# Macaron block on eight cores: r of the first feed-forward's blocks 2 to 7 from seven products instead of eight

**Trace summary.** How to read it: one execution, slowest core, us unless ns; L and a number is a source line. 1 busy time by engine, 2 the same in 40 slices (tenths; PEclk the granted TensorE clock), 3 DMA queues, 4 the chain that set the end, 5 groups by cost and what they waited for, 6 DMA issues and landing times.

```text
span 1393.7 us, 22224 instructions; the slowest of 8 cores (1390.5 to 1393.7 us)
## 1 busy us (share of the span) xinstructions
PE 1356.3 (97%) x6653; PEld 657.6 (47%) x6784; DVE 809.5 (58%) x1558; ACT 622.4 (45%) x1081; POOL 303.2 (22%) x420
## 2 busy tenths in 40 slices
PE   4999999999999999999999999999999999999998
PEld 2444444444444444444444444444444446655654
DVE  5767888862455314433442525344755887788874
ACT  4636555544233324231332333323333647777774
POOL 5065555444400000000110101111322400000000
PEclk9999999999999999999999999999999999999999
DMA  9876666436760001443443434365667955555633
GB/s 203 163 182 153 165 177 144 143 82 138 162 109 1 1 0 28 96 118 72 120 91 68 121 97 101 92 153 120 172 132 184 215 103 93 84 81 84 115 54 74
DMA packets 201205, 156.51 MB, mean 112 GB/s; under 512 B 169968, under 2 KB 169968, under 8 KB 201088
## 3 DMA queue, kind: packets, MB, share of 16 engines
q1 hardware_dynamic: 175312, 76.31, 26.6%
q0 software_dynamic: 25312, 78.66, 25.2%
q10 hardware_dynamic: 464, 0.11, 0.0%
HBM read 76.65 MB, written 58.75 MB: 97 GB/s over the span
## 4 chain that ended last, share of the span: by engine, by line
PE 89%; DVE 5%; issue 2%; DMA 1%; ACT 1%; POOL 1%; SPq 0%; DVEq 0%; POOLq 0%; ACTq 0%
PE ps L950 16%; PE ps L971 15%; PE ps L1066 11%; PE ps L776 8%; PE ps L938 8%; PE ps L763 8%; PE ps L769 7%; PE ps L926 6%; PE ps L1049 5%; PE ps L884 4%; DMA xs<-x 1%; PE ps L894 1%; DVE xr L1105 1%; DVE bn L1077 1%; DVE xk L1105 1%
## 5 line engine op out<-in xcount | busy, mean ns | idle before, releaser
L950 PE MATMUL ps<-K,Q 128*128 128x512 bf16 (+3 forms) x1133 | 232.1, 361 | 1.0
L971 PE MATMUL ps<-V,pT 128*128 128x512 bf16 x1031 | 231.3, 379 | 1.3
L1781 ACT ACTIVATE pc<-ps,nmax 128x512 bf16<-128x512 f32 (+1 forms) x144 | 93.7, 651 | 272.6 <-DVE nmax L1347 187.1
L950 PEld LDWEIGHTS ps<-K,Q 128*128 128x128 bf16 x1152 | 110.6, 98 | 122.1 <-issue 0.2
L971 PEld LDWEIGHTS ps<-V,pT 128*128 128x128 bf16 x1056 | 102.4, 98 | 120.7
L1373 DVE SCALAR_TENSOR_TENSOR x<-ps,linv,x 128x1024 f32<-128x1024 f32 x32 | 41.0, 1283 | 195.8 <-PE ps L971 195.3
L763 PE MATMUL ps<-xk,wk 128*128 128x512 bf16 x628 | 142.1, 382 | 5.3 <-DVE xk L1105 3.8
L1344 DVE TENSOR_REDUCE cmax<-ps 128x1 f32<-128x512 f32 (+1 forms) x144 | 93.0, 646 | 86.5 <-PE ps L950 78.0
L776 PE MATMUL ps<-wv,relu 128*128 128x512 bf16 x611 | 137.1, 379 | 2.8 <-DVE r L1203 1.6
L769 PE MATMUL ps<-wr,xr 128*128 128x512 bf16 x564 | 126.1, 379 | 0.6
L610 POOL TENSOR_TENSOR rstd<-ve,half 128x1 f32<-128x1 f32 x96 | 69.0, 719 | 239.7 <-DVE ve L1081 238.2
(11 more groups left out here) (159 smaller groups left out, 1868.0 us busy)
## 6 DMA issues: line engine op xcount, KB each, us to landing
xs<-x SPq DMA_DIRECT2D x32, 512.0 KB, 4.9
S_x<-xs POOLq DMA_DIRECT2D x32, 512.0 KB, 3.4
x<-S_x SPq DMA_DIRECT2D x32, 512.0 KB, 4.5
out<-x POOLq DMA_DIRECT2D x32, 512.0 KB, 4.8
out<-r POOLq DMA_DIRECT2D x30, 512.0 KB, 7.6
S_n<-xn POOLq DMA_DIRECT2D x32, 256.0 KB, 6.3
wk<-wk POOLq DMA_DIRECT2D x16, 256.0 KB, 7.8
wr<-wr POOLq DMA_DIRECT2D x16, 256.0 KB, 10.1
```

The lines of the kernel that those rows point to most:

```text
L950: t = e.matmul(bank(p)[:, 0:w], q3[:, k, 128 * (i % 4):128 * (i % 4) + 128], K[:, c, k, 0:w], start=(k == 0), stop=(k == 7 and c < len(wid ...
L971: t = e.matmul(bank(p + h), c3(pT[g % RING], 128)[:, j, :], V[:, 4 * c + j, 512 * h:512 * h + 512], start=(a == 0 and j == 0), stop=(a == ...
L1781: e.activation(pc[g % RING][:, 0:w], bank(b)[:, 0:w], AF.Exp, bias=nmax[s][:, c:c + 1], scale=0.03125, accum_out=csum[s][:, c:c + 1]).then ...
```

**Timings so far.**

| | us |
|---|---|
| median of 3 runs | 1396.22 |
| lowest of 3 runs | 1395.79 |
| the profiled execution | 1395.25 |
| its span on the slowest core | 1393.7 |
| spans of the eight cores | 1390.5 to 1393.7 |
| PE busy in the span | 1356.3 (97%) |
| DVE busy | 809.5 (58%) |
| ACT busy | 622.4 (45%) |
| POOL busy | 303.2 (22%) |

**Task.**

```python
def ffn(x):                                  # per sequence, x is (4096, 1024)
    x_prev = concatenate([zeros, x[:-1]])
    xr = mu_r * x + (1 - mu_r) * x_prev
    xk = mu_k * x + (1 - mu_k) * x_prev
    r = sigmoid(xr @ W_r.T)
    k = square(relu(xk @ W_k.T))
    return r * (k @ W_v.T)

x = x + 0.5 * ffn(layernorm(x))              # first feed-forward
x = x + attention(layernorm(x))              # one causal softmax over all 1024 channels:
                                             # q, k, v, then w_o
x = x + 0.5 * ffn(layernorm(x))              # second feed-forward
```

**Patch.** For blocks 2 to 7, r is formed by the Strassen-Winograd scheme: for each of two halves (q = 0, 1), products 1 to 7, each of four matmuls of 512 columns, so 56 instead of 64 matmuls. k and v stay plain. The order of TensorE in a block is given by `first_order`. The sums of the weight `wr` are formed once, by `dve_weight_sums1`, the sums of `xr` once in each block, by `dve_sums2`. ScalarE copies product 1 into the PSUM bank of product 2, copies products 6 and 7 into the r buffers, and VectorE adds products 3 and 5 to them. There are four r buffers instead of two. The mixes of the next block are no longer one fused operation for each chunk, but a scaling and an addition: `dve_scaled` and `act_scaled` multiply by mu, `dve_onto_shifted` adds the shifted rows. The order of normalizing, loading and gating in a block is new on all engines. To make room for the sums, the turned blocks 2 to 7 of `K` are not turned when a tile is normalized: the tile is stored to a DRAM tensor `S_n2`, and `sp_block` turns a whole block of 512 rows out of it, block 2 inside block 7, blocks 3 to 7 behind it. In block 9, r tiles 2 and 3 use the buffers `x_last`, which wait for other events than before.

```diff
--- before.py
+++ after.py
@@ -115,6 +115,18 @@
 
 
 ORDER2 = second_order()
+
+
+def first_order(n):
+
+
+    return ([("k", n, oc) for oc in range(7)] + [("r", n, 0, 1), ("r", n, 0, 5), ("k", n, 7)]
+            + [("r", n, 0, p) for p in (6, 2, 7)] + [("r", n, 1, 1), ("r", n, 1, 5), ("r", n, 0, 4), ("r", n, 1, 6)]
+            + [("r", n, 0, 3), ("r", n, 1, 2), ("r", n, 1, 7), ("v", n, 0), ("r", n, 1, 4), ("r", n, 1, 3)]
+            + [("v", n, m) for m in (1, 2, 3)])
+
+
+HOLD = 2
 BLK = list(range(NB)) + list(range(NB - 1, -1, -1))
 
 
@@ -194,8 +206,14 @@
         if n > NB:
             continue
         if 2 <= n < NB:
-            for oc in range(8):
-                put(("k", n, oc), late[oc])
+            for key in first_order(n):
+                if len(key) == 4:
+                    put(("W",) + key, {1: 4, 6: 4, 7: 4, 4: 4, 2: 6, 5: 0, 3: 0}[key[3]] + key[2])
+                elif key[0] == "k":
+                    put(key, late[key[2]])
+                else:
+                    put(key, (2, 6, 4, 0)[key[2]], 2)
+            continue
         if n == 0:
             for what in "rv":
                 for m in range(4):
...
     S_n3 = nc.dram_tensor("S_n3", [PAD + T, D], BF16, kind="Internal").ap()
     id_d = nc.inline_tensor(np.eye(128, dtype=ml_dtypes.bfloat16), "id_d").ap()
     mask_d = nc.inline_tensor(np.triu(np.full((128, 128), NEG), 1).astype(ml_dtypes.bfloat16), "mask_d").ap()
@@ -275,6 +294,8 @@
         "r": [at(f"r1_{k}", 1024, F32, aR2 + 32768 + 4096 * k) for k in range(2)],
     }
     r_first = [at(f"r0_{k}", 1024, F32, aK + 40960 + 4096 * k) for k in range(2)]
+    F1["tr"] = at("tr1", 8192, BF16, aK + 24576).ap().rearrange("p (t c d) -> p t c d", t=4, c=4)
+    F1["sr"] = at("sr1", 4096, BF16, aK + 16384).ap().rearrange("p (t c s) -> p t c s", t=4, c=4)
     xk_second = at("xk1_1", 4096, BF16, aK + 8192)
     relu_first = at("relu0", 4096, BF16, aK + 16384)
...
+    def sigmoids_before(n):
+
+        return 4 * (n - 2) if n < NB else 24 + 4 * (n - NB - 1)
 
     def r_buf(n, m):
+        if n == NB + 1 and m >= 2:
+            return x_last[m]
         if n >= NB:
             return F2["r"][m]
-        return r_first[m - 2] if n == 0 and m >= 2 else ff(n)["r"][m % 2]
+        if n == 0 or n > 1:
+            return r_first[m - 2] if m >= 2 else F1["r"][m]
+        return F1["r"][m % 2]
+
+    def sr_tr(what, n):
+        return (F1["sr"], F1["tr"]) if n < NB else (s2[what], t2[what])
 
     pr = [nc.alloc_psum_tensor(f"ps{k}", [128, 1024], F32) for k in range(4)]
...
@@ -462,23 +512,39 @@
 
     def sp_keys(e, t):
         e.wait_ge(nrm_done[1], t + 1)
...
             wait_full(e, ("k", 1, 7))
...
-                wait_emptied(e, ("v", 0, m))
-            e.wait_ge(add_done, 4)
-        elif t // 4 == 6:
+        e.dma_start_transpose(out=K[:, t // 4, :, 128 * (t % 4):128 * (t % 4) + 128],
+                              in_=n2_buf(t)[:]).then_inc(kT_ld[t % 2], 16)
+
+    def sp_block(e, b):
+
+        for k in range(2):
+            e.wait_ge(n2_st[k], 16 * (NT // 2 - 4) if b > 5 else 16 * (2 * b - 2))
+        if b == HOLD:
+            wait_full(e, ("W", "r", NB - 1, 1, 3))
+        elif b == 5:
+            e.wait_ge(add_done, NT)
+        elif b == 6:
             for k in (22, 23):
                 e.wait_ge(x1_st[k % XS], 16 * (k // XS + 1))
-        elif t // 4 == 7:
-            wait_full(e, ("r", 6, 3))
-        e.dma_start_transpose(out=K[:, t // 4, :, 128 * (t % 4):128 * (t % 4) + 128],
...
@@ -979,8 +1067,15 @@
         for m in range(4):
             pe_turn(e, m)
         pe_start(e)
-        for n in range(1, NB):
-            pe_ffn(e, n)
+        pe_ffn(e, 1)
+        for n in range(2, NB):
+            for key in first_order(n):
+                if len(key) == 4:
+                    pe_product2(e, *key)
+                elif key[0] == "k":
+                    pe_k(e, n, key[2])
+                else:
+                    pe_v(e, n, key[2])
         pe_fold(e, "M", gv, go, g_ld["v"], g_ld["o"])
         for q, p in VORDER:
             if q == "V":
...
@@ -1206,6 +1310,7 @@
         dve_start(e)
         for t in range(8, 12):
             dve_stats1(e, t)
+        dve_weight_sums1(e)
         dve_gate(e, 0, 0)
         dve_gate(e, 0, 1)
         dve_stats2(e, 0)
@@ -1228,27 +1333,38 @@
         dve_stats2(e, 5)
         dve_stats1(e, 15)
         for n in range(2, NB):
+            more = n + 1 < NB
             dve_gate(e, n - 1, 3)
+            if n > 2:
+                dve_onto_shifted(e, n, "xr", 0)
+                dve_onto_shifted(e, n, "xr", 1)
+                dve_edge(e, n)
+                dve_stats2(e, 4 * n - 3)
+            dve_sums2(e, "r", n)
             dve_stats2(e, 4 * n - 2)
+            dve_stats1(e, 4 * n + 8)
             dve_stats2(e, 4 * n - 1)
-            dve_stats1(e, 4 * n + 8)
+            if more:
+                dve_diff_all(e, n + 1)
+                dve_scaled(e, n + 1)
+            dve_combine(e, "r", n, 0, 5)
+            if more:
+                dve_onto_shifted(e, n + 1, "xk", 0)
             dve_stats1(e, 4 * n + 9)
-            if n + 1 < NB:
-                dve_diff_all(e, n + 1)
-                dve_xk(e, n + 1, 0, 8)
-                dve_xr(e, n + 1, 0, 5)
+            dve_combine(e, "r", n, 0, 3)
+            if more:
+                dve_onto_shifted(e, n + 1, "xk", 1)
+            dve_combine(e, "r", n, 1, 5)
+            dve_stats1(e, 4 * n + 10)
             dve_gate(e, n, 0)
-            if n + 1 < NB:
-                dve_xr(e, n + 1, 5, 8)
+            dve_combine(e, "r", n, 1, 3)
             dve_gate(e, n, 1)
-            if n + 1 < NB:
-                dve_edge(e, n + 1)
-            for m in range(2):
-                dve_stats2(e, 4 * n + m)
-                dve_stats1(e, 4 * n + 10 + m)
+            dve_stats2(e, 4 * n)
+            dve_stats1(e, 4 * n + 11)
             dve_gate(e, n, 2)
         dve_gate(e, NB - 1, 3)
         dve_fold(e, "M", M, 1, 4)
+        dve_stats2(e, NT - 3)
         dve_stats2(e, NT - 2)
         dve_stats2(e, NT - 1)
         dve_fold(e, "M", M, 5, 8)
...
@@ -1266,6 +1382,20 @@
         dve_values(e)
         dve_fold(e, "A", A, 1, 16)
 
+    def dve_weight_sums1(e):
+
+        e.wait_ge(edge_done, 2)
+        e.wait_ge(wr_ld, 128)
+        w = c3(F1["wr"], 1024)
+        b11, b12, b21, b22 = w[:, 0:4, 0:512], w[:, 0:4, 512:1024], w[:, 4:8, 0:512], w[:, 4:8, 512:1024]
+        t1, t2_, t3, t4 = (F1["tr"][:, k] for k in range(4))
+        e.tensor_sub(t1, b12, b11).then_inc(t_done, 1)
+        e.tensor_sub(t3, b22, b12).then_inc(t_done, 1)
+        e.wait_ge(t_done, 1)
+        e.tensor_sub(t2_, b22, t1).then_inc(t_done, 1)
+        e.wait_ge(t_done, 3)
+        e.tensor_sub(t4, b21, t2_).then_inc(t_done, 1)
+
     def dve_weight_sums(e, stage, c):
 
         m4 = c3(M, 1024)
...
@@ -1487,20 +1616,22 @@
 
     def dve_scaled(e, n):
 
-        e.wait_ge(d_done, NB + 9 + 2 * (n - NB - 2))
-        if n == NB + 2:
+        if n > NB:
+            e.wait_ge(d_done, NB + 9 + 2 * (n - NB - 2))
+        if n < NB or n == NB + 2:
             wait_full(e, ("k", n - 1, 7))
         else:
             wait_full(e, ("W", "k", n - 1, 1, 3))
         for c in range(8):
-            e.tensor_scalar(c3(F2["xk"])[:, c, :], c3(F2["xr"][n % 2])[:, c, :], mu[:, 8 + c:9 + c], None,
+            e.tensor_scalar(c3(xk_buf(n))[:, c, :], c3(ff(n)["xr"][n % 2])[:, c, :], mu[:, 8 + c:9 + c], None,
                             ALU.mult).then_inc(mk_done, 1)
 
     def dve_onto_shifted(e, n, which, j):
 
         xf = c3(xnf_buf(n), W)[:, :, PAD - 1:W - 1]
-        dst, scaled_, done = ((F2["xk"], mk_done, xk_done) if which == "xk" else (F2["xr"][n % 2], mr_done, xr_done))
-        e.wait_ge(scaled_, 8 * (n - NB - 2) + 4 * j + 4)
+        dst, scaled_, done = ((xk_buf(n), mk_done, xk_done) if which == "xk"
+                              else (ff(n)["xr"][n % 2], mr_done, xr_done))
+        e.wait_ge(scaled_, scaled_before(n) + 4 * j + 4)
         z = c3(dst)[:, 4 * j:4 * j + 4, :]
         e.tensor_add(z, z, xf[:, 4 * j:4 * j + 4, :]).then_inc(done, 4)
 
@@ -1519,16 +1650,20 @@
         of = {5: 7, 3: 6}[p]
         wait_emptied(e, ("W", what, n, q, of))
         b, h = wait_filled(e, ("W", what, n, q, p))
+        if n < NB:
+            r = halves(what, n, q, p)
+            e.tensor_add(r, b, r).then_inc(h, 1)
+            return
         t = part2[of][q]
         if what == "k":
             e.tensor_add(columns(n, q, p), b.rearrange("p (a s) -> p a s", a=2),
                          t.rearrange("p (a s) -> p a s", a=2)).then_inc(h, 1)
         elif what == "r":
-            e.wait_ge(out_st[q if p == 3 else q + 2], 16 * (n - NB))
+            wait_sent(e, n, q if p == 3 else q + 2)
             e.tensor_add(halves(what, n, q, p), b, t).then_inc(h, 1)
         else:
             e.scalar_tensor_tensor(t, b, 0.5, t, ALU.mult, ALU.add).then_inc(h, 1)
```

(123 more changed lines are left out.)

94 lines of the change are left out of this document (61 added, 33 removed).

**Predicted.** TensorE was taken to bound the kernel in blocks 2 to 7. Removed work of 10.3 us, less 2.4 us of waits and 1 us for weight sums, gave 6.9 us less: 1389.3 us, range 1385 to 1396.

**Effect.** New time over old: 1.0062, so slower.

| | before | changed |
|---|---|---|
| median of 20 runs, us | 1397.21 | 1408.45 |
| span of the profiled execution, us | 1393.7 | 1406.4 |
| spans of the eight cores, us | 1390.5 to 1393.7 | 1398.7 to 1406.4 |

The ratio of the changed kernel to the kernel before is 1.0062, with a 95% interval of 1.0038 to 1.0085: slower, and clear of the noise. The medians are of all runs and stand 11.2 us or 0.8% apart, while the ratio is of those runs alone in which the cores of neither die were held at a lower clock. The forecast was 1389.3 us, in a range of 1385 to 1396.

A forecast was written before the change was run, and what follows sets the result against it.

The forecast's parts named there:

- 2.4 us for six blocks: Blocks 2 to 7: TensorE waits for ScalarE or VectorE to empty banks, 0.4 us a block, 2.4 us together.
- 1 us for the sums of the weight: Four VectorE sums of wr, early in a busy stretch where TensorE already waits 1.6 us for a gate: 1 us more.
- the path of K through DRAM: Turning K by blocks has over 20 us of slack behind block 7 and costs nothing.
- fits, with little to spare: Blocks 2 to 7: VectorE, about 35 us in a block, and ScalarE, about 34 of 39.7 us, both fit.
- splitting the mixes `xk` and `xr`: VectorE in each block: the split mix gives back about as much as four combines of 0.687 us and the xr sums add.
- The removed work: Blocks 2 to 7: 8 matmuls fewer in each, 48 x 0.2155 = 10.3 us, all on the path.
- The likeliest way to the other side: VectorE, slowed by GpSimd's adds, exceeds 39.7 us a block; late last gate, TensorE idles 2.5 us each; about 1401 us.

**Why the prediction was wrong.**

The main cause: the removed matmuls were worth 1.50 us a block, 9.0 us in six blocks, and about 20 us of new waiting of TensorE and of half clock behind it took their place. The forecast had priced all waiting at 3.4 us: 2.4 us for six blocks, 1 us for the sums of the weight, and nothing for a load. The largest part, 8.3 us, is a weight for which TensorE waited 6.9 us on the slowest core.

**The load of the weight behind the first feed-forward: about 8.3 us, not in the forecast at all.** The step that failed is a term put at nothing: the forecast looked at the path of K through DRAM, held that it cost nothing, and gave no thought to the loads of the two weights of the product M, which stands behind block 7. All behind that product took 1003.3 us before and 1003.4 after, so there K's path cost nothing. In the new order the last normalization that frees the place of the first weight runs in block 7 instead of at the end of block 6. The loads start 25.7 us ahead of the block's end instead of 33.7, they took 32.3 us to land (29.4 before), and TensorE stands for 6.9 us on the slowest core. The product's first microseconds then ran at half clock, and it took 29.7 us instead of 27.8. With three quarters of the first load asked for at the start of block 7, and nothing else changed, the kernel took 1399.77 instead of 1408.45 us, and the stretch from block 7 through the product became 8.3 us shorter. The turn of one block of K out of DRAM, which the new order puts into block 7, has a small part in it: with that turn put behind the load the stretch up to the product took 45.1 us, against 45.8 to 46.5 in the kernels that leave both in place.

**VectorE "fits, with little to spare": wrong as to when, right as to the sum.** The forecast summed VectorE's work over a block, found 35 of 39.7 us, and took 0.4 us for a block of waits. In block 4 VectorE was busy 35.5 us. ScalarE, for which the forecast wrote 34 us (its own terms add up to 36), was busy 31.0. The forecast even named GpSimd's adds as the danger, and still took it that splitting the mixes `xk` and `xr` would give back what the combines and sums cost. The combines and sums cost 5.5 us in block 4; the mixes fell only from 13.0 us in a block to 10.3, where with additions of 1.22 us they would have fallen to 7.0. The new order puts the two additions into `xr` at the start of a block, where two of GpSimd's residual adds of 2.36 us run. They took 5.74 us together and not 2.44, so the combine that empties a PSUM bank for the next product came late, and TensorE waited 1.5 to 1.6 us on the slowest core in each of blocks 3 to 5, which lasted 41.6 to 41.8 us. Blocks 6 and 7, which have no new input tiles to take statistics of, have 6 us less on VectorE (29.2 us in block 6) and no such wait. With GpSimd's adds cut to 16 columns (left out of the computation) the additions took 1.24 us each and each block 39.94: 1.7 us a block, 5.2 us in three. With the scalings of `xk` moved behind the combine instead, and nothing left out, the 1.5 us waits went and waits of up to 0.7 us for ScalarE's copies came, also in block 6: 1.8 us less over blocks 3 to 6. The Trainium skill, in the page "SBUF — State Buffer", section "Who interferes with whom", states that an operation of VectorE with two inputs in SBUF contends with a GpSimd instruction that reads SBUF, and that the pair of ports that they share is an exclusive lock. The trace agrees: the additions took 2.17 to 3.65 us with the adds and 1.22 to 1.25 without, and in block 4 the 5.74 us of the two are about the 1.1 us that the first add still ran, the 2.35 us of the second, and twice 1.22 us.

**The sums of the weight at 1 us, and the entry of block 2: 6.0 us lost.** Blocks 1 and 2 took 117.0 us. The kernel before took 112.5, and 1.5 less than that, 111.0, was to be had. The step that failed is the price of the first changed block: 1 us for the sums of the weight and 0.4 us for a block's waits, and 6.0 us were found. The sums are 1.2 to 1.7 us of it: with them cut to 16 columns the two blocks took 115.3 us, against 116.5 to 117.1 in kernels with the sums whole and the order there untouched. The rest is in a place that the forecast passed over: ScalarE and VectorE came into block 2 some 10 us behind TensorE in the kernel before too (first relu at 122.8 us, difference of block 3 at 134.0 us), and its order, with 16 matmuls on one pair of banks, did not need them. The new order needs a freed bank after nearly every four matmuls, and TensorE waited 2.6 us for a gate and 3.9 us for a relu. Here too the waits were followed by half clock, with weight loads 0.43 us apart. The Trainium skill, in the page "TensorE: Matmul & The Clock Gate", section "Wait — 56ns, not 53.3ns?", gives 426.7 ns from one matmul of 512 columns to the next at 1.2 GHz and about 215.7 ns at 2.4 GHz; the trace agrees with both, 0.43 and 0.2155 us.

What the cure of these two blocks would be is open. With four relus of block 2 moved forward on ScalarE and nothing else changed they took 116.5 us, no less than the untouched order (the relu wait became waits for a combine and for copies). With that move, the early load and the combine ahead of the scalings it was 115.6. With the relus and the load early, GpSimd's adds from block 2 on and the weight sums cut it was 118.6, since now block 3's last turned tile was late and the combine stood behind it; with the combine ahead of that, 116.5, since the next combine stood behind it. The lowest of all variants is 115.3. That each cure brings out the next late operation in an in-order queue is seen; that reordering alone could remove the loss is not shown. GpSimd's adds of block 1 also hold VectorE here (one sum of `xr` took 2.66 us instead of 0.69), and no variant took them out. Leaving r of block 2 in its old form was not tried.

**The removed work: 10.3 us forecast, 9.0 us found.** 48 matmuls at 0.2155 us are 10.3. A block without waits lasts 39.94 us and not 39.65: most of the difference is a gap of 0.22 us ahead of product 7 of the first half, in each of these blocks.

The account closes where it could be tried. With the relus and the load early, GpSimd's adds and the weight sums cut, five blocks were 1.50 us shorter each than before, and blocks 1 and 2 together 6.1 us longer: 1.4 us less by the stretches, and 1394.45 us were measured beside 1395.61. With the combine of block 2 moved too, the stretches give 3.5 us less, and 1393.46 us were measured beside 1397.1.

With the three stretches taken out of the changed kernel's median, 1408.45 - 8.3 - 5.2 - 6.0 = 1389 us. That this is the forecast's own figure is partly chance: the forecast had 3.4 us of waits in it, priced the removed work 1.3 us too high, and started from a median of the kernel before that was 1.0 us lower. What failed was the claim that next to nothing beside TensorE would reach it. The likeliest way to the other side was named rightly in that GpSimd's adds slow VectorE. But VectorE was not over 39.7 us in a block, and the wait was for a combine inside the block and not for the last gate; and at 2.5 us in every block it was mis-sized: it was 1.7 us, in three blocks, 5.2 of some 20 us.

**What to carry to other kernels.**

When work is taken off the engine that bounds the kernel, sum the work of the helper engines up to the place in the block at which each of their results is needed, not over the block: the new products need a bank freed every 0.9 us, and a helper that was 10 us late without harm becomes the limit. Look at what a reordering does to the moment at which a buffer comes free for a load that is used much later: 8 us less lead on the first of two weights cost 8.3 us, the largest of the three losses. And do not put VectorE's operations with two inputs in SBUF where GpSimd's large adds run; here that one placement cost 1.7 us a block.

**What the hardware showed that was not expected.**

A wait of TensorE can cost more than its length. In the changed kernel the 3.9 us wait at block 2 and the 6.9 us wait at the product M were each followed by a stretch at a granted clock of 0.50, and the product, whose matmuls never waited again, took 29.7 us instead of 27.8 on the median core; with a wait of 1.1 us or less ahead of it, in four variants, it took 27.8 on every core. Single waits of 1.5 to 1.8 us in blocks 3 to 5 left the clock at 1.00 on all eight cores. Between these it went either way: with the helpers lightened and the combine of block 2 moved, a wait of 2.61 us on core 4 left the clock at 1.00, and one of 2.13 us on core 6 at the same place was followed by half clock. Core 4 and then core 6, from the end of that wait (the third column from the right is the clock):

```profile
144.00:152.00 8.00, 7.85 (x36) 3.58 (x38) 6.44 (x10) 8.00 (x12) 2.15 (x7) 1.00 0.53 162
144.00:148.00 4.00, 3.99 (x11) 1.51 (x12) 3.66 (x7) 4.00 (x6) 0.86 (x3) 0.57 0.32 61
```
